# Window attention in two layers: TensorE's stream aligned to blocks of 256 instructions, and ACT and VectorE reordered

## The diff under test

`xn_hi` and `xn_lo` get two buffers each, by step number. On ACT, rounding (`high_part`) and the first half of the output copy of the step before open the step, the first key copy follows the queries, and both copies of the transposed probabilities stand together, as do both exponentials. On VectorE, inverted sums and the table of the next scores come ahead of the statistics. On TensorE, `addr_align` pads the instruction stream at three kinds of places, so that what follows begins at a set slot of a block of 256 instructions.

```diff
--- before.py
+++ after.py
@@ -119,6 +119,8 @@
 
 
 
+FETCH_BLOCK = 256
+PE_SLOT_START, PE_SLOT_K, PE_SLOT_V = 114, 129, 160
 CHAN, MEAN, PAD, SPREAD, VAR = {"A": 1, "B": 2}, 3, 3, 4, 4
 
 
@@ -199,8 +201,8 @@
 
 
         xn = [sb(f"xn{i}", [128, WINS * WPAD]) for i in range(3)]
-        xn_hi = sb("xn_hi", [128, TOK], F32R)
-        xn_lo = sb("xn_lo", [128, TOK], F32R)
+        xn_hi = [sb(f"xn_hi{i}", [128, TOK], F32R) for i in range(2)]
+        xn_lo = [sb(f"xn_lo{i}", [128, TOK], F32R) for i in range(2)]
         q_t = sb("q_t", [128, TOK])
         k_pair = sb("k_pair", [128, WINS, 2, N])
         v_sb = [sb(f"v_sb{i}", [128, PAIRS, CH]) for i in range(3)]
@@ -459,8 +461,8 @@
 
                 pool.wait_ge(hi_done, st.n + 1)
                 nc.gpsimd.tensor_tensor(
-                    xn_lo[:, :].rearrange("p (w q) -> p w q", q=N), windows_of(xn[st.n % 3]),
-                    xn_hi[:, :].bitcast(F32).rearrange("p (w q) -> p w q", q=N), ALU.subtract).then_inc(lo_done, 1)
+                    xn_lo[st.n % 2][:, :].rearrange("p (w q) -> p w q", q=N), windows_of(xn[st.n % 3]),
+                    xn_hi[st.n % 2][:, :].bitcast(F32).rearrange("p (w q) -> p w q", q=N), ALU.subtract).then_inc(lo_done, 1)
 
             def normalise_probs(st, half):
 
@@ -542,8 +544,8 @@
             def high_part(st):
 
                 at_least(act, norm_done, st.n + 1)
-                at_least(act, k_done, st.n)
-                nc.scalar.copy(xn_hi[:, :].rearrange("p (w q) -> p w q", q=N), windows_of(xn[st.n % 3]))\
+                at_least(act, k_done, st.n - 1)
+                nc.scalar.copy(xn_hi[st.n % 2][:, :].rearrange("p (w q) -> p w q", q=N), windows_of(xn[st.n % 3]))\
                     .then_inc(hi_done, 1)
 
             def take_outputs(st, a):
@@ -561,27 +563,24 @@
             act.wait_ge(banks_set, 2)
 
             def step(u, before, prev, cur, nxt, after, later):
+                if after is not None:
+                    high_part(after)
+                if before is not None:
+                    take_outputs(before, 0)
                 if nxt is not None:
                     if nxt.stream == "B" and nxt.strip == 0:
                         act.wait_ge(weights_ready["B"], 1)
                     copy_queries(nxt)
-                if after is not None:
-                    high_part(after)
+                    copy_keys(nxt, 0)
                 if prev is not None:
                     copy_probs(prev, 0)
+                    copy_probs(prev, 1)
                 if nxt is not None:
                     copy_keys(nxt, 1)
-                if prev is not None:
-                    copy_probs(prev, 1)
                 if cur is not None:
                     exponentials(cur, 0)
-                if nxt is not None:
-                    copy_keys(nxt, 0)
-                if cur is not None:
                     exponentials(cur, 1)
                 at_phase(cur, (MEAN, VAR), stat_copy(act), order="BA")
-                if prev is not None:
-                    take_outputs(prev, 0)
                 if nxt is not None:
                     copy_values(nxt)
                 if prev is not None:
@@ -718,24 +717,23 @@
                     subtract_max(cur, 1)
                 if before is not None:
                     add_residual(before)
-                if cur is not None:
-                    sum_probs(cur, 0)
-                earlier = step_at(u - 3)
-                if earlier is not None and earlier.stream == "A":
-                    x1_stats(earlier)
                 if cur is None and after is not None:
                     for c in EARLY_STATS[u]:
                         chunk_stats(c)
                     if nxt is not None:
                         prepare_weights("B")
-                if cur is not None and cur.stream == "A" and cur.strip + STAT_LEAD < TOTAL:
-                    chunk_stats(cur.strip + STAT_LEAD)
                 if cur is not None:
+                    sum_probs(cur, 0)
                     invert_sums(cur, 0)
                     sum_probs(cur, 1)
                     invert_sums(cur, 1)
                 if nxt is not None:
                     add_table(nxt)
+                earlier = step_at(u - 3)
+                if earlier is not None and earlier.stream == "A":
+                    x1_stats(earlier)
+                if cur is not None and cur.stream == "A" and cur.strip + STAT_LEAD < TOTAL:
+                    chunk_stats(cur.strip + STAT_LEAD)
                 for stream in "AB":
                     at_phase(cur, (CHAN[stream],), lambda phase, s, image: s == stream and channel_stats(s, image))
 
@@ -749,6 +747,7 @@
                 for _ in range(count):
                     nc.tensor.matmul(o_banks[:, 1, 0:CH], group_avg[:, :], group_avg[:, :], start=True, stop=True)
 
+            nc.tensor.addr_align(FETCH_BLOCK, offset=PE_SLOT_START)
             pe.wait_ge(group_loaded, 16)
             pe.wait_ge(banks_set, 2)
             warm_up(WARM[0])
@@ -764,10 +763,10 @@
 
                 w_high, w_low = w_hi[st.stream], w_lo[st.stream]
                 cols = slice(part * CH, (part + 1) * CH)
-                nc.tensor.matmul(bank[:, 0:TOK], w_high[:, cols], xn_hi[:, :], start=True, stop=False)
-                nc.tensor.matmul(bank[:, 0:TOK], w_low[:, cols], xn_hi[:, :], start=False, stop=False)
+                nc.tensor.matmul(bank[:, 0:TOK], w_high[:, cols], xn_hi[st.n % 2][:, :], start=True, stop=False)
+                nc.tensor.matmul(bank[:, 0:TOK], w_low[:, cols], xn_hi[st.n % 2][:, :], start=False, stop=False)
                 at_least(pe, lo_done, st.n + 1)
-                return nc.tensor.matmul(bank[:, 0:TOK], w_high[:, cols], xn_lo[:, :], start=False, stop=True)
+                return nc.tensor.matmul(bank[:, 0:TOK], w_high[:, cols], xn_lo[st.n % 2][:, :], start=False, stop=True)
 
             def scores():
 
@@ -840,6 +839,8 @@
                     at_least(pe, hi_done, nxt.n + 1)
                     at_least(pe, y_taken, nxt.n - 3)
                     project(nxt, q_bank, 0).then_inc(q_done, 1)
+                    if before is not None:
+                        nc.tensor.addr_align(FETCH_BLOCK, offset=PE_SLOT_K)
                     project(nxt, k_bank, 1).then_inc(k_done, 1)
                 if prev is not None:
                     if cur is not None:
@@ -849,6 +850,8 @@
                     transpose_probs(prev, 1)
                 if before is not None:
                     project_outputs(before, nxt)
+                    if nxt is not None:
+                        nc.tensor.addr_align(FETCH_BLOCK, offset=PE_SLOT_V)
                 if nxt is not None:
                     values(nxt, prev)
                 group_averages(pe, cur, prev)
```

## The computation

```python
def layer(x, shift):                      # x: (64, 56, 56, 128)
    v = group_norm(x, groups=32)          # no affine part
    v = roll(v, -shift)                   # layer A: shift 3, layer B: 0
    w = windows(v, 7)                     # (64*64, 49, 128)
    q, k, vv = split(w @ qkv_w + qkv_b)   # 4 heads of 32
    a = q @ k.T * scale + table           # A: mask of the shifted windows, B: relative bias
    o = softmax(a) @ vv
    return x + roll(unwindow(o @ proj_w + proj_b), shift)
x = layer(x, 3); x = layer(x, 0)
```

## Where the time went without the edit

| what | before |
|---|---|
| median of 3 runs | 736.89 us (730.2 to 795.62) |
| the profiled execution's own time | 732.14 us |
| its span, slowest core | 730.3 us |
| TensorE matmul busy | 698.4 us (96%) |
| TensorE weight load busy | 609.4 us (83%) |
| VectorE busy | 652.4 us (89%) |
| ACT busy | 647.6 us (89%) |
| GpSimd busy | 574.0 us (79%) |
| chain of waits | PE 87%, issue 4%, ACT 3%, DMA 2%, DVE 2%, POOL 1%, ACTq 1% |
| DMA queue of kind "instruction", q8 | 123 packets, 2.02 MB |
| granted clock of the 8 cores, mean | 0.98 to 0.994 |

### Its profile

How to read it: one execution, slowest core, us unless ns; L and a number is a source line. 1 busy time by engine, 2 the same in 40 slices (tenths; PEclk the granted TensorE clock), 3 DMA queues, 4 the chain that set the end, 5 groups by cost and what they waited for, 6 DMA issues and landing times.

```text
span 730.3 us, 36596 instructions; the slowest of 8 cores (725.4 to 730.3 us)
## 1 busy us (share of the span) xinstructions
PE 698.4 (96%) x15440; PEld 609.4 (83%) x15440; DVE 652.4 (89%) x1352; ACT 647.6 (89%) x1442; POOL 574.0 (79%) x642
## 2 busy tenths in 40 slices
PE   5699999999999999999999999999999999999996
PEld 4588788888888888888888888878888888888883
DVE  4689899999989999999899999979899999999995
ACT  1498899999989999999899999979999999999994
POOL 2487698788877888888788888868898897889771
PEclk9899999999999999999999999999999999999997
DMA  8310120110110111111011111000000000001111
GB/s 220 108 29 3 38 70 3 50 48 26 54 49 24 50 48 42 38 48 48 27 52 49 37 38 53 26 15 24 19 22 25 27 14 25 26 31 41 40 45 46
DMA packets 22314, 30.59 MB, mean 42 GB/s; under 512 B 4823, under 2 KB 21000, under 8 KB 22152
## 3 DMA queue, kind: packets, MB, share of 16 engines
q1 hardware_dynamic: 21032, 27.85, 12.5%
q10 hardware_dynamic: 1120, 0.40, 0.2%
HBM read 15.36 MB, written 12.85 MB: 39 GB/s over the span
## 4 chain that ended last, share of the span: by engine, by line
PE 87%; issue 4%; ACT 3%; DMA 2%; DVE 2%; POOL 1%; ACTq 1%; SPq 0%; POOLq 0%
PE low_banks L779 15%; PE low_banks L805 14%; PE low_banks L791 13%; PE o_banks L821 12%; PE q_bank L833 11%; PE q_bank L767 6%; PE q_bank L770 3%; PE q_bank L768 3%; PE k_bank L770 3%; PE k_bank L768 3%; PE k_bank L767 3%; DMA ident<-in_ident 1%; POOL probs L471 1%; DMA xr<-in_x 1%; ACT probs L513 1%
## 5 line engine op out<-in xcount | busy, mean ns | idle before, releaser
L471 POOL TENSOR_TENSOR probs<-probs,inv_sums 128x392 f32<-128x392 f32 x256 | 213.5, 852 | 116.9 <-DVE inv_sums L711 113.3
L703 DVE TENSOR_REDUCE sums<-probs 128x8 f32<-128x392 f32 x256 | 138.2, 540 | 19.7 <-ACT probs L513 18.9
L513 ACT ACTIVATE probs<-logits 128x392 f32<-128x392 f32 x256 | 140.8, 550 | 0.6 <-DVE logits L672 0.6
L672 DVE TENSOR_TENSOR logits<-low_banks,neg_max 128x392 f32<-128x392 f32 x256 | 132.8, 560 | 4.4
L791 PE MATMUL low_banks<-ident,probs 113*113 113x113 f32 x1024 | 129.7, 267 | 4.1 <-POOL probs L471 2.7
L791 PEld LDWEIGHTS low_banks<-ident,probs 113*113 113x113 f32 x1024 | 124.1, 179 | 9.3 <-POOL probs L471 4.9
L461 POOL TENSOR_TENSOR xn_lo<-xn,xn_hi 128x392 fp32r<-128x392 f32 x128 | 121.1, 946 | 12.5 <-ACT xn_hi L546 12.5
L664 DVE TENSOR_REDUCE neg_max<-low_banks 128x16 f32<-128x784 f32 x128 | 124.7, 974 | 4.5
L521 ACT COPY probs_t<-low_banks 128x392 f32<-128x392 f32 x256 | 122.6, 479 | 3.8 <-PE low_banks L791 3.7
L779 PE MATMUL low_banks<-k_pair,q_t 64*49 64x98 f32 x4096 | 116.9, 248 | 6.9 <-issue 4.6
L344 POOL TENSOR_SCALAR xn<-x1r,cur_mean_B,cur_rstd_B 128x392 f32<-128x392 f32 x64 | 109.2, 1707 | 1.3 <-issue 1.3
(11 more groups left out here) (95 smaller groups left out, 1209.8 us busy)
## 6 DMA issues: line engine op xcount, KB each, us to landing
out<-y_t SPq DMA_DIRECT2D x64, 196.0 KB, 2.9
xr<-in_x SPq DMA_DIRECT2D x56, 206.5 KB, 3.5
xr<-in_x SPq DMA_DIRECT2D x8, 295.0 KB, 3.0
bias_tab<-in_bias_rev SPq DMA_DIRECT2D x49, 0.8 KB
mask_tab<-in_mask SPq DMA_DIRECT2D x1, 392.0 KB, 8.6
w_qkv_B<-in_qkv_w_B SPq DMA_DIRECT2D x1, 192.0 KB, 7.6
w_qkv_A<-in_qkv_w_A ACTq DMA_DIRECT2D x1, 192.0 KB, 6.1
group_avg<-in_group ACTq DMA_DIRECT2D x1, 64.0 KB, 3.5
```

Source lines behind the costliest of these rows:

```text
L471: nc.gpsimd.tensor_tensor(heads, heads, inv, ALU.mult).then_inc(probs_done, 1)
L513: nc.scalar.activation(heads_of(st, half).rearrange("p h j k -> p j h k")[:, :, :, 0:N], logits[:, half], ACT.Exp).then_inc(exp_done, 1)
L672: nc.vector.tensor_tensor(logits[:, half], pair_scores(half).rearrange("p (j h k) -> p j h k", h=2, k=N), top, ALU.add).then_inc(shifted, 1)
L703: nc.vector.tensor_reduce(sums[:, 2 * half:2 * half + 2, :].rearrange("p h j -> p (h j)"), heads_of(st, half).rearrange("p h j k -> p (h j ...
```

## A guess before measuring

TensorE was taken to bound the steady part. Regular steps 13 us less, alignment and earlier tables 5 us less, value product 5 us more: 13 us below the profiled 732 us, so 719, stated as 720 us, range 705 to 737.

## On the chip

The kernel now needs 3.0% less time.

The changed kernel takes 711.50 us (median of 4 runs, 710.38 to 712.06); the kernel before, beside it, 734.84 us. The ratio is 0.9701, 95% interval 0.9643 to 0.9758: 3.0% faster. It leaves out one execution of the kernel before that took 795.62 us in a slower state of the chip, which the median of 734.84 us still holds. The profiled execution took 711.8 us, its span is 710.0 us on core 0.

A forecast was written before the change was run, and what follows sets the result against it.

The forecast's parts named there:

- the whole irregular loss of 13 us: Over 128 steps, some 0.10 us a step between mean 5.37 and undisturbed 5.27 us, which the change can take away.
- TensorE bounds the steady part: In the steady part TensorE is busy 97 to nearly 100 of every 100 us; an undisturbed step takes 5.27 us.
- Alignment and earlier tables together: Fetch boundary always inside the attention products, after padding, and table before statistics on VectorE: 5 us less.
- Orders of ACT and VectorE: VectorE inverts first sums before statistics, so GpSimd normalises probabilities some 0.4 us earlier and transposes are late less often.
- the second exponential no longer stands behind that copy: On ACT, the second exponential no longer waits behind a key copy; listed as a help, without its own size.
- The later copy ahead of the value product: First transposed probabilities' copy ends about 0.17 us later, partly hidden by the output projection: 0.04 us a step, 5 us lost.
- a 0.17 us stall in each step: Strongest contrary case: value product stalls fully every step, pads cost 0.05 us more; adds 28 us, ending near 755 us.

## Looking back

### Why the prediction was right in time and sign, and which of its terms were not

The main cause of the 3.0% is that TensorE no longer stops inside runs of instructions that await nothing, and the alignment of its instruction stream is what ends these stops. In the old kernel TensorE stopped in the middle of its scores and projections for 0.4 to 2.0 us eight times from 60 to 660 us, 9.0 us in all on the profiled core. In seven kernels with alignment no such stop is left in these 600 us on any core. Put into the old kernel alone, alignment took the time from about 734 to 719.45 us (ratio 0.9797); taken out of the new one, it cost 6.8 us (718.28 against 711.50 us). The two new orders, added to a kernel with two buffers, gave 3.0 us with alignment (714.53 to 711.50 us) and 11.7 us without (730.00 to 718.28 us). The second buffer gave 4.9 us with alignment (719.45 to 714.53 us) and some 3 us without. So what each part is worth depends on what stands already: alignment is the largest of the three if it comes first, the orders are if it comes last. The two orders alone in the old kernel were not run.

Time and direction: 720 us was forecast with 705 to 737 us as the range, and 711.50 us was measured. The gain was taken too small: 13 us forecast of the profiled execution, about 20 us measured. The chances leaned the other way than the result: 0.47 for a change within 2%, 0.42 for faster by more. And the sum came as near as it did by luck in part. It counted the whole irregular loss of 13 us as gone and then 5 us more for alignment and earlier tables, which are what removes such loss; it had nothing for the usual step, and 5 us for a stall that never came. The terms one by one ("usual step" is the median distance from one query copy to the next):

- TensorE bounds the steady part, an undisturbed step of 5.27 us is its own work, and only what lies above can be taken away: half right, and the main miss. The irregular part fell as forecast in kind, from 17.4 to 10.1 us above the usual step on the profiled cores, not by the whole. But 5.27 us was no floor: the usual step fell to 5.19 us, some 10 us over the run. It was a loop through ACT: query copy, rounding, copies, last key copy, scores, query projection. With one buffer for the rounded input the rounding waited for the key projection and began 0.59 us after the query copy, with two 0.48 us. Two buffers alone brought the usual step to 5.19 or 5.20 us, aligned or not. TensorE's busy share of 97 to nearly 100% did not show it: the delays are 0.04 us ahead of the scores and 0.03 us behind their start, and no row of idle time lists them.
- The two buffers for the rounded input and its difference have no term in the sum. They were worth 4.9 us with alignment and some 3 us without (ratio 0.9959), where longer gaps took most of the shorter step back.
- Alignment and earlier tables together: 5 us forecast. The alignment alone was worth 6.8 to 15 us. The term was mis-sized. The chain of waits had an "issue 4%" that the prediction didn't follow up; the stops are part of that, but most of it is something else, since 3% is left after the change.
- Orders of ACT and VectorE: GpSimd's normalisation was to begin some 0.4 us earlier, with transposes less often late. It began 0.17 us earlier (3.97 against 4.14 us behind the query copy, medians on the profiled cores), and the waits for it ahead of the transposes grew from 1.8 to 3.2 us. The prediction also took the moves on the two engines as separate helps, and they depend on each other. Aligned and with two buffers, both old orders take 714.53 us, VectorE's new one alone 714.46 us, ACT's new one alone 722.09 us, both 711.50 us. ACT's new order is a loss of 7.6 us unless VectorE inverts ahead of its statistics; then the pair gains 3.0 us. With ACT's new and VectorE's old order the transposes took 0.06 us longer a step. With VectorE's new and ACT's old order the scores waited 5.9 us, in 13 steps, for the last key copy, which in the step read stood behind an exponential that waited for VectorE. That the second exponential no longer stands behind that copy, as the prediction said, is thus less the point than that the copy no longer stands behind the first.
- The later copy ahead of the value product: forecast as 0.17 us later and 5 us lost. The weight load did start later, by 0.08 us on average (0.578 against 0.499 us behind the output projection's), and the stretch from there to the attention was as much shorter (1.191 against 1.272 us). The sum is 1.769 against 1.771 us: nothing lost. The output projection was still running and hid it (after the change the profile lists no wait of the value product's matmuls from 60 to 660 us), so the danger of a 0.17 us stall in each step never came.

Open stays why a stream that drifts against the blocks stops TensorE. In the traces a block is fetched in a 16 KB packet (2.02 MB in 123 packets), about one for each step, and most fetches of the drifting stream cost nothing. But all 149 stops listed in three kernels without alignment end 1.2 to 1.7 us after the end of such a packet, so it is likely that TensorE stood there for the block just fetched. Of the 28 stops over 0.9 us on the old kernel's eight cores, 24 followed fetches that began up to 0.5 us ahead of the scores, and four followed fetches that began 0.3 to 0.8 us behind their start. Moving the boundary so that most fetches begin just ahead of the scores gave 711.47 us and no stop. So the nearness is not the cause by itself, and what else a drifting stream brings wasn't isolated. Why the two orders take away 8.7 us of what the alignment would (11.7 against 3.0 us) is explained in part: with two buffers and without alignment, the stops sum to 8.7 us a core in the old orders and to 3.1 us in the new ones.

On the fetch itself, the Trainium skill, "Runtime: NRT & Kernel Launch", section "Instruction fetch mechanics", says that the sequencer refills in blocks of 16 KiB, 256 instructions, by a queue of its own, and that crossing a boundary is mostly hidden. The trace agrees on the size of a block. On the cost it agrees for most crossings and not for all: 0.4 to 2.0 us was lost at eight of some 110 on the profiled core, and 6.8 to 15 us in all went with aligning them.

### What to carry to other kernels

When an unrolled step has nearly as many instructions as a fetch block, as here, padding the stream of the limiting engine so that every step looks alike is worth a try; look first for rows whose releaser is "issue" in the middle of a run of instructions that await nothing. Don't take the usual step for an engine's floor because that engine is busy all the time: follow one step from an instruction back to itself and see whether another engine stands in the loop without a pause. Try orders of two engines together, since one alone can lose what the pair gains. And take a part both out of the new kernel and into the old one before its worth is told: here the two numbers were 6.8 and 15 us.

### What the hardware showed that was not expected

- TensorE stopped for 1.5 and 1.7 us, by the profile's rows, and for up to 2.4 us on other cores, within one run of 32 rows that share one wait at their head (after 25 rows at 214.7 us, after 26 at 483.0 us).
- All 149 such stops in three kernels without alignment end 1.2 to 1.7 us after the end of a packet of the instruction queue.
- 1,307 padding instructions, some 10 in each step, cost nothing that can be measured: the usual step is 5.27 us with and without them in the old kernel, 5.19 us in the new one.
- Successive activations overlap: without its wait for the key projection the rounding started 0.11 us before the query copy ahead of it had ended. With the wait, which was met some 0.1 us before its start, it began only at the copy's end. Whether the wait itself or the lost overlap made those 0.11 us wasn't separated.
